# Mixer and first attention tiles in one written order per engine, with the feed-forward weights made ternary on ScalarE

## The edit

In the stretch between the two loops the mixer's and the attention's stages are no longer called as whole steps. Each engine gets a list of single stages, attention stages first where both stand ready; the stages themselves do what they did. The helper `Tile` carries a tile's number and its buffer's number, and the functions of the mixer and the attention are split into one function per stage (`deviation`, `output_scales`, `normal`, `rowmax`, ...) with the old bodies. The transposes of the last two normalized groups go to another PSUM bank. The fourth value buffer is the filled buffer VF itself, so one DMA copy of it goes away. The feed-forward weights are no longer compared with thresholds on VectorE: ScalarE multiplies by 1/s and adds 12582912, which rounds, and then takes the sign of the result less that number. The six DMA transposes of these weights go one per step over steps 6 to 11. In the diff below the split of the functions and the renamed calls are left out.

```diff
+    ps_x1t_last = psum[:, 7, :].rearrange("p (g c t) -> p g c t", g=G, c=DC)
...
+    def beside_attention(d):
+
+        return isinstance(d, int) and d >= NG - 2
+
+    def turned_normal(d):
+
+        return ps_x1t_last if beside_attention(d) else ps_x1t
...
+        def turn_normal(d, b=None):
+            pe.wait_ge(x1s_done, d + 1)
+            if b is not None:
+                pe.wait_ge(oo_done, b + 1)
+            if beside_attention(d):
+                pe.wait_ge(Y_done, NG)
+                pe.wait_ge(Q_done, d)
+            wait(pe, X1T_done, d)
+            for k in range(G):
+                for j in range(DC):
+                    ins = pe.transpose(turned_normal(d)[:, k, j], X1S[:, k, j * P:(j + 1) * P], ident[:])
+            ins.then_inc(x1T_done, 1)
...
-    V = [region_g[:, i * H * R:(i + 1) * H * R].rearrange("p (h r) -> p h r", r=R) for i in range(NB)]
     VF = sb("VF", [P, H, R])
+    V = [region_g[:, i * H * R:(i + 1) * H * R].rearrange("p (h r) -> p h r", r=R) for i in range(NB - 1)] + [VF[:]]
...
-    wabs = sb("fwabs", [P, n_w]); thr = sb("fthr", [P, n_w]); nthr = sb("fnthr", [P, n_w])
+    wabs = sb("fwabs", [P, n_w]); rscale = sb("frscale", [P, n_w]); unround = sb("unround", [P, 1])
...
-        dve.tensor_scalar(thr[:], wmean[:, 4:4 + n_w], 0.5, None, ALU.mult)
-        dve.tensor_scalar(nthr[:], wmean[:, 4:4 + n_w], -0.5, None, ALU.mult).then_inc(thr_done, 1)
-        dve.wait_ge(thr_done, 1)
-
-    def ternary(dve, n):
-
-        wait(dve, ter_done, n)
-        dve.tensor_scalar(low, raw[:, n], nthr[:, n:n + 1], None, ALU.is_lt).then_inc(low_done, 1)
-        dve.wait_ge(low_done, n + 1)
-        blocks = "p (k b d) -> p b k d"
+        dve.memset(unround[:], -ROUND32)
+        dve.reciprocal(rscale[:], wmean[:, 4:4 + n_w]).then_inc(thr_done, 1)
+
+    def rounded(act, n):
+
+        act.wait_ge(thr_done, 1)
+        act.activation(raw[:, n], raw[:, n], ACT.Copy, bias=ROUND32, scale=rscale[:, n:n + 1]).then_inc(round_done, 1)
+
+    def signs(act, n):
+
+        act.wait_ge(round_done, n + 1)
         for b in range(2):
-            whole = [z.rearrange(blocks, b=2, d=P)[:, b] for z in (raw[:, n], low, ter[:, n])]
-            half = [z.rearrange("p (b k d) -> p b k d", b=2, d=P)[:, b] for z in (raw[:, n], low, ter[:, n])]
-            of, to = (whole, half) if n < 2 else (half, whole)
-            ins = dve.scalar_tensor_tensor(out=to[2], in0=of[0], scalar=thr[:, n:n + 1], in1=of[1],
-                                           op0=ALU.is_gt, op1=ALU.subtract)
+            whole = [z.rearrange("p (k b d) -> p b k d", b=2, d=P)[:, b] for z in (raw[:, n], ter[:, n])]
+            half = [z.rearrange("p (b k d) -> p b k d", b=2, d=P)[:, b] for z in (raw[:, n], ter[:, n])]
+            source, to = (whole[0], half[1]) if n < 2 else (half[0], whole[1])
+            ins = act.activation(to, source, ACT.Sign, bias=unround[:, 0:1])
         ins.then_inc(ter_done, 1)
 
-    def turned(sp, n):
+    def turned(sp, n, b):
 
         sp.wait_ge(ter_done, n + 1)
-        for b in range(2):
-            sp.dma_start_transpose(FW[:, 2 * n + b].rearrange("p (k q) -> p k q", q=P),
-                                   ter[:, n, b * IC * P:(b + 1) * IC * P]).then_inc(FW_in, 16)
-
...
-        TURN = 5
+        TURN = 6
+        x = attn["steps"].tile
...
-                    if s < 2:
-                        for k in range(3) if s == 0 else (3,):
+                    attn["steps"].tiles_at(step, s)
+                    if s == 0:
+                        for k in range(3):
                             sp.wait_ge(mixer["uo_done"], 2 * k + 2)
                             attn["copy_values"](sp, k)
-                    if TURN <= s < TURN + ffw["n_w"]:
-                        ffw["turned"](sp, s - TURN)
+                    if TURN <= s < TURN + 2 * ffw["n_w"]:
+                        ffw["turned"](sp, (s - TURN) // 2, (s - TURN) % 2)
...
-                mixer["steps"].loop(pool, mix)
-
-                def attend(k, low=True):
-                    pool.wait_ge(mixer["Q_done"], k // 2 + 1)
-                    attn["steps"].at(att, k, low=low)
-
-                mixer["steps"].at(mix, M_END)
+                mixer["steps"].loop(pool, mix["step"])
+
+                mixer["steps"].at(mix["step"], M_END)
                 pool.wait_ge(tables["tables_done"], 1)
-                attend(0)
-                mixer["steps"].at(mix, M_END + 1, before_scales=lambda: attn["steps"].at(att, 1, turn=False))
-                attend(1, low=False)
-                attn["steps"].at(att, 2, turn=False)
-                mixer["steps"].at(mix, M_END + 2, before_bias=lambda: attend(2, low=False))
-                attend(3)
-                mixer["steps"].at(mix, M_END + 3)
-                attend(4)
-                mixer["steps"].at(mix, M_END + 4)
+                pool.wait_ge(mixer["Q_done"], 2)
+                att["keys"](x(0))
+                att["queries"](x(0))
+                att["keys_low"](x(0))
+                att["queries_low"](x(0))
+                att["keys"](x(1))
+                att["queries"](x(1))
+                mix["means"](6)
+                mix["deviation"](5)
+                att["keys_low"](x(1))
+                att["queries_low"](x(1))
+                mix["output_scales"](7)
+                att["keys"](x(2))
+                att["queries"](x(2))
+                mix["biased"](5)
+                att["keys_low"](x(2))
+                att["queries_low"](x(2))
+                mix["deviation"](6)
+                mix["means"](7)
+                att["keys"](x(3))
+                att["queries"](x(3))
+                mix["deviation"](7)
+                mix["biased"](6)
+                attn["steps"].tiles_at(att, 4)
+                mix["biased"](7)
                 for s in range(BESIDE, A_LOOP):
-                    attend(s)
+                    pool.wait_ge(mixer["Q_done"], s // 2 + 1)
+                    attn["steps"].tiles_at(att, s)
...
-                def attend(k):
-                    if k > 0:
-                        act.wait_ge(attn["V_in"][k - 1], 16)
-                    attn["steps"].at(att, k)
-
-                mixer["steps"].at(mix, M_END)
+                mixer["steps"].at(mix["step"], M_END)
                 act.preload_act_table_set("exp_and_others")
-                attend(0)
-                mixer["steps"].at(mix, M_END + 1)
-                attend(1)
-                mixer["steps"].at(mix, M_END + 2, before_normal=lambda: attend(2))
-                attend(3)
-                mixer["steps"].at(mix, M_END + 3)
-                attend(4)
-                mixer["steps"].at(mix, M_END + 4)
+                att["context"](x(0))
+                att["keys"](x(0))
+                act.wait_ge(attn["V_in"][0], 16)
+                att["values"](x(0))
+                mix["output_squares"](7)
+                mix["queries"](4)
+                att["context"](x(1))
+                mix["variance"](5)
+                att["keys"](x(1))
+                act.wait_ge(attn["V_in"][1], 16)
+                att["values"](x(1))
+                ffw["rounded"](act, 0)
+                ffw["signs"](act, 0)
+                att["context"](x(2))
+                att["keys"](x(2))
+                act.wait_ge(attn["V_in"][2], 16)
+                att["values"](x(2))
+                mix["normal_turned"](5)
+                ffw["rounded"](act, 1)
+                mix["variance"](6)
+                mix["queries"](5)
+                ffw["signs"](act, 1)
+                att["context"](x(3))
+                att["exp"](x(0), 0)
+                att["keys"](x(3))
+                mix["variance"](7)
+                att["exp"](x(0), 1)
+                att["values"](x(3))
+                att["exp"](x(0), 2)
+                mix["normal_turned"](6)
+                att["context"](x(4))
+                att["exp"](x(0), 3)
+                mix["queries"](6)
+                att["keys"](x(4))
+                att["exp"](x(1), 0)
+                att["sums"](x(0))
+                mix["normal_turned"](7)
+                mix["queries"](7)
+                ffw["rounded"](act, 2)
+                ffw["signs"](act, 2)
...
                 att = attn["vector"](dve)
-                mixer["steps"].at(mix, M_END)
-                attn["steps"].at(att, 0)
-                mixer["steps"].at(mix, M_END + 1, before_OT=lambda: ffw["ternary"](dve, 0),
-                                  before_normal=lambda: attn["steps"].at(att, 1))
-                ffw["ternary"](dve, 1)
-                mixer["steps"].at(mix, M_END + 2, before_normal=lambda: attn["steps"].at(att, 2))
-                attn["steps"].at(att, 3)
-                ffw["ternary"](dve, 2)
-                mixer["steps"].at(mix, M_END + 3)
-                attn["steps"].at(att, 4)
-                mixer["steps"].at(mix, M_END + 4)
-                attn["steps"].at(att, 5)
+                mixer["steps"].at(mix["step"], M_END)
```

(246 more changed lines are left out.)

848 lines of the change are left out of this document (397 added, 451 removed).

## What the kernel has to compute

```python
# mixer: a gated recurrence with ternary weights and activations rounded to 8 bits
i = silu(bitlinear(x, Wi)) * (1 - f);  f = sigmoid(bitlinear(x, Wf))
h = scan(h[t] = f[t] * h[t-1] + i[t])
o = rmsnorm(bitlinear(x, Wg)) * g_norm_weight * (h * sigmoid(h))
x = layernorm(x + bitlinear(o, Wo))
# cross attention: 32 heads of 8 channels, keys and queries rotated by positions
q, k = rope(x @ Wq), rope(ctx @ Wk);  v = ctx @ Wv
x = layernorm(x + softmax(q k^T / sqrt(8)) v @ Wout + bout)
# feed-forward, 256 -> 1024 -> 256, ternary weights
wq, ws = clip(round(w / s), -1, 1), s        # s = mean(|w|) + 1e-5
x = layernorm(x + qlinear(silu(qlinear(x, w_gate)) * qlinear(x, w_up), w_down))
```

## Where the time went without the edit

| what | before |
|---|---|
| median of 3 runs, us | 368.94 (366.89 to 369.64) |
| the profiled execution, us | 370.17 |
| its span, us | 368.5 |
| busy PE / DVE / ACT / POOL, us | 255.3 / 291.6 / 235.0 / 217.3 |
| mean granted PE clock | 0.897 |

### Profiler output for the unedited kernel

One profiled execution on the slowest core, in us unless ns is written; L12 is line 12 of the kernel. 1 busy time (PEld: TensorE's weight loads), 2 busy tenths in 40 slices (PEclk: granted clock), 3 DMA queues, 4 the chain that ended last, 5 costly groups with the idle time before them and its releaser, 6 DMA issues.

```text
span 368.5 us, 9732 instructions
## 1 busy us (share of the span) xinstructions
PE 255.3 (69%) x3092; PEld 158.2 (43%) x3092; DVE 291.6 (79%) x634; ACT 235.0 (64%) x482; POOL 217.3 (59%) x523
## 2 busy tenths in 40 slices
PE   0348547777626562879788888888777578998962
PEld 0125335555414231445445445445454335555532
DVE  5986896888967776548788999889875579999972
ACT  4746654566622213457668777787677467999993
POOL 6310634455699868257668888888412143767673
PEclk9996889899985658589989999999999698999997
DMA  6992010010102531227753644333300000001011
GB/s 182 335 341 39 10 52 7 1 57 0 67 0 57 109 65 21 20 48 127 139 108 67 81 71 87 77 81 58 60 5 3 1 0 2 29 28 43 28 45 57
DMA packets 59505, 24.04 MB, mean 65 GB/s; under 512 B 48208, under 2 KB 58192, under 8 KB 59472
## 3 DMA queue, kind: packets, MB, share of 16 engines
q1 hardware_dynamic: 59472, 23.62, 28.2%
HBM read 9.32 MB, written 2.10 MB: 31 GB/s over the span
## 4 chain that ended last, share of the span: by engine, by line
PE 31%; DVE 29%; issue 14%; POOL 12%; ACT 7%; DMA 3%; SPq 2%; DVEq 1%; POOLq 0%; ACTq 0%
DVE M L975 9%; PE psum L1085 6%; PE psum L1064 5%; PE psum L1119 4%; ACT PB L896 3%; PE psum L1153 2%; PE psum L1408 2%; PE psum L394 2%; DMA CS<-in_ctx_dram 2%; DVE region_q L1383 2%; PE psum L467 2%; DVE NI L341 1%; PE psum L427 1%; DVE xabs L494 1%; DMA region_w<-in_L_attn_Wg_dram 1%
## 5 line engine op out<-in xcount | busy, mean ns | idle before, releaser
L975 DVE TENSOR_REDUCE M<-psum 128x8 f32<-128x1024 f32 x64 | 77.7, 1214 | 22.5 <-PE psum L1085 22.2
L896 ACT ACTIVATE PB<-psum,exp_scale 128x1024 f32<-128x1024 f32 x64 | 71.5, 1117 | 23.4 <-PE psum L1090 22.6
L1119 PE MATMUL psum<-PB,region_g 128*32 128x128 f32 x1024 | 43.6, 289 | 5.1 <-issue 4.4
L1085 PE MATMUL psum<-kt,region_t 32*128 32x128 f16 x512 | 27.7, 231 | 18.7 <-DVE M L975 13.1
L1408 PE MATMUL psum<-FW,FXT 128*128 128x512 f16 x128 | 33.2, 406 | 6.4 <-DVE FXT L1388 4.0
L1085 PEld LDWEIGHTS psum<-kt,region_t 32*128 32x128 f16 x512 | 16.2, 98 | 45.5 <-issue 21.0
L1119 PEld LDWEIGHTS psum<-PB,region_g 128*32 128x32 f32 x1024 | 25.8, 113 | 11.4 <-issue 7.2
L1090 PE MATMUL psum<-region_t,kt 32*128 32x128 f16 x512 | 26.6, 225 | 1.1 <-ACT PB L896 1.0
L1383 DVE TENSOR_TENSOR region_q<-region_q,psum 128x512 f32<-128x512 f32 x32 | 20.6, 683 | 3.9 <-PE psum L1408 2.9
L1064 PE MATMUL psum<-WkvS,CT 128*128 128x512 f32 x32 | 22.7, 797 | 0.7 <-ACT CT L867 0.7
L1351 ACT ACTIVATE region_q<-psum,gs 128x512 f32<-128x512 f32 x32 | 20.5, 686 | 3.9 <-PE psum L1408 3.9
(11 more groups left out here) (207 smaller groups left out, 775.0 us busy)
## 6 DMA issues: line engine op xcount, KB each, us to landing
X<-in_x_dram SPq DMA_DIRECT2D x4, 512.0 KB, 7.5
region_g<-VF SPq DMA_DIRECT2D x4, 512.0 KB, 3.0
out_dram<-X SPq DMA_DIRECT2D x16, 128.0 KB, 1.7
region_k<-in_L_ffn_w_gate_dram SPq DMA_DIRECT2D x1, 1024.0 KB, 11.4
region_k<-in_L_ffn_w_up_dram SPq DMA_DIRECT2D x1, 1024.0 KB, 9.8
region_k<-in_L_ffn_w_down_dram SPq DMA_DIRECT2D x1, 1024.0 KB, 10.7
CS<-in_ctx_dram SPq DMA_DIRECT2D x16, 64.0 KB, 2.1
region_w<-in_L_attn_Wi_dram SPq DMA_DIRECT2D x1, 256.0 KB, 3.7
```

The lines of the kernel that those rows point to most:

```text
L896: act.activation(PB[r % 2][:], ps_P, ACT.Exp, scale=exp_scale[:, 0:1]).then_inc(exp_done, 1)
L975: dve.tensor_reduce(M[:, j:j + 2, n:n + 4], ps_L, AX.X, ALU.max).then_inc(max_done, 1)
L1085: ins = pe.matmul(ps_L[:, b, k], QT[i][rows, n + k], KT[i][rows, n + k], start=True, stop=True, tile_position=(R * (j + b), 0))
L1119: ins = pe.matmul(ps_v[R * g:R * g + R, c], V[(ph - lag) % NB][:, h], PB[r % 2][:, g // 2, 2 * (g % 2) + e], start=(e == 0), stop=(e == 1) ...
```

## A guess before measuring

The prediction took a serial chain through GpSimd, VectorE, DMA and the mixer's last groups to bound the stretch between the loops. It summed 8 + 7 - 4.5 to about 10.5 us saved, forecasting 358.5 us, range 352 to 367.

## Timing with the edit

Run time went down by 1.3%.

| what | before | after |
|---|---|---|
| median, us | 369.29 (4 runs, 366.89 to 370.47) | 363.20 (4 runs, 362.88 to 364.12) |
| ratio to before | 1 | 0.9871, 95% interval 0.9828 to 0.9913 |
| the profiled execution, us | 370.17 | 362.90 |
| its span, us | 368.5 | 361.1 |
| busy PE / DVE / ACT / POOL, us | 255.3 / 291.6 / 235.0 / 217.3 | 253.5 / 278.1 / 246.8 / 209.2 |

A forecast was written before the change was run, and what follows sets the result against it.

The forecast's parts named there:

- What bounds the stretch: From about 98 to 160 us, between mixer loop and steady attention loop: a serial chain bounds, no engine is near full.
- Eight stretched GpSimd instructions: Between the loops, some eight GpSimd instructions stretched beside VectorE's three ternary passes: 8 us of GpSimd time back.
- Of GpSimd's 17 us of idle time the written order saves 7: Between the loops, rotations follow one another instead of waiting behind whole mixer steps: about 7 of 17 us idle go.
- The third weight stands ahead of an exponential: On ScalarE, two ternary weights hide in free time; the third, directly ahead of the second tile's exponential, costs about 4.5 us.
- One half turned per step: Turning one half of a feed-forward weight by DMA per step smooths the queue, counted as nothing.

## Looking back

### Why the prediction was right in direction and too large

The main cause of the measured gain is that GpSimd is no longer slowed by VectorE's ternary passes. With this part alone (old order, weights on ScalarE) the kernel took 363.37 us, the whole change takes 363.20 us; the kernel before took 368.93 us beside the first and 369.29 us beside the second. With VectorE kept busy for the same 4.2 us at the same three places by maxima that leave GpSimd alone, it still took 362.98 us.

- *What bounds the stretch: a serial chain over GpSimd and the others, no engine near full.* Held. Filling VectorE for 12.7 us changed nothing measurable, while shorter GpSimd instructions did.
- *Eight stretched GpSimd instructions give 8 us back, nearly all on its chain.* Mechanism right, size off. The GpSimd time is there in the kernel with only the weights moved to ScalarE: the key rotation of tile 0 went from 4.7 us (101.85 to 106.55 us) to 2.4, the output scales of the last group from 6.4 (111.33 to 117.76 us) to 3.5, the two rotations of tile 3 from 7.5 (138.37 to 145.86 us) to 4.7, together 8.1 us. At the end 5.6 us of it arrived (368.93 - 363.37). Some 1.9 us of the difference went to ScalarE's second weight, which stood ahead of a value copy for which TensorE waited 4.60 us: by the starts of VectorE's row maxima the lead over the kernel before fell from 4.3 to 2.5 us there. The rest is not accounted for.
- *Of GpSimd's 17 us of idle time the written order saves 7.* This step failed. Of the two waits it named, together 5.2 us, the one for ScalarE's key copy of tile 3 fell from 2.08 to 0.85 us and the one for VectorE's copy of it grew from 3.12 to 5.08 us. GpSimd's idle time between 98 and 160 us rose from 17.0 to 21.7 us; with only the weights moved to ScalarE it was 21.8 us, so the order saved none of it. The order alone, with the passes on VectorE, took 369.82 us, the same as before (ratio 0.997 to 1.0049), and on top of the weights' move it added nothing (363.20 against 363.37 us). In the changed kernel the first tiles do come forward, by 18.5 us at the last row maximum of tile 1, and it gave 13.5 us of that back by the third maximum of tile 3. The forecast looked at waits of GpSimd that would go and not at the waits that one strict list puts on the other engines: when VectorE makes its copies of tile 3 and the last normalization ahead of the third row maximum of tile 2, for which it waits 3.21 us, and nothing else is altered, the kernel takes 357.49 us.
- *The third weight stands ahead of an exponential and costs 4.5 us.* Right: TensorE waited 3.42 us for that exponential, and with only the weight's two ScalarE steps moved into gaps the kernel took 359.55 us, 3.65 us less. The runs do not separate 3.65 from 4.5 us.
- *One half turned per step counts as nothing.* Not tested by itself. The lead over the kernel before rises from 5.0 to 8.0 us within tile 5 and ends at 6.6 us; with only the weights moved to ScalarE, where both halves are still turned in one step, it rises there too, from 5.4 to 8.4 us. So that rise is no sign of a gain, and no run shows that turning single halves gained or lost time.

Term by term the sum was 8 + 7 - 4.5 = 10.5 us. As differences of measured kernels it reads 5.6 for the relief, 3.8 for the order when the third weight is out of its way (363.37 - 359.55), less 3.65 for that weight: 5.8 us, against 6.1 us between the medians. Such differences add up by construction, so this does not check the split, and with each ratio's interval reaching 1.6 to 4 us to either side the terms are rough. The order's 3.8 us, about half of what was put down for it, and the third weight's cost nearly cancel, so the whole change is worth about what the relief is worth. The two moves together (the third weight into gaps, the last normalization earlier) took 359.96 us, and not 353.8 us as the sum of their savings would have it, so these terms depend on one another; the split is that of this sequence of edits, no more. What a best order would be worth stays open.

### What to carry to other kernels

Work on VectorE in a stretch where VectorE is a third idle can still lengthen the kernel, if GpSimd is on the chain beside it: look at the durations of GpSimd's instructions under it, not at VectorE's busy share. A written order can lose in one place what it gained in another. Follow the lead of one repeated instruction over the stretch, and where the lead falls, look which entry of which list stands behind a wait that it doesn't need. Work put into a gap has to be placed again when something else moves, since the gap moves too.

### What the runs showed of the hardware

Beside VectorE's `scalar_tensor_tensor` over two SBUF tiles, a GpSimd instruction takes about as long as one VectorE instruction, however small it is: in the kernel before, a 128x128 product of 0.51 us took 1.49 us, beside two VectorE instructions of 2.97 us together, and a 128x2 product of 0.20 us took 1.25 us, beside two of 2.48 us. Beside VectorE's `tensor_reduce` of an SBUF tile it kept its 0.51 us. The compare ahead of each such pair, a `tensor_scalar` with one SBUF input (128x2048, float32 to float16, 1.27 us), slowed GpSimd as well: a 128x2 instruction that takes 0.69 us with the weights on ScalarE took 1.64 us beside it. The Trainium skill, "SBUF — State Buffer", section "Who interferes with whom", says that a VectorE instruction with two SBUF inputs contends with a GpSimd instruction that reads SBUF, and that `tensor_reduce` never contends on trn2; the traces agree on both, with the numbers above.

The projection of the last group, eight products of 128x256 in float32, took 1.99 us where the granted clock was 1.00 (2.4 GHz) and 3.78 us where it was 0.50 (1.2 GHz). Windows over it, of the kernel after and of the one in which VectorE normalizes the last group one row maximum earlier; the granted clock is the third number from the end:

```profile
core 0: us, PE busy (x) PEld busy (x) DVE busy (x) ACT busy (x) POOL busy (x), PEclk, DMA share, GB/s
147.00:150.80 3.80, 3.78 (x8) 2.52 (x8) 0.00 (x0) 0.00 (x0) 3.72 (x6) 0.50 0.42 86
```

```profile
142.50:144.50 2.00, 1.97 (x8) 1.44 (x8) 0.00 (x0) 0.00 (x0) 1.92 (x5) 1.00 0.55 114
```

Ahead of it TensorE had stood for 2.76 us and 0.69 us in the first, for 1.06 us in the second. So a wait taken off the chain saved more than its own length there: the normalization started 5.0 us sooner, the projection took 1.8 us less, and the next row maximum came 6.5 us sooner. The whole kernel took 5.7 us less, where 2 to 3 were expected.
